# Four fused layers on one core: stage barriers replaced by single waits, a masked convolution moved to TensorE, slice statistics merged

## The chip, the cores and the metric

The kernel runs on one core of a Trainium2 chip. The core has a matrix engine (TensorE, PE in the rows; its weight loads are PEld), a vector engine (VectorE, DVE), an activation engine (ScalarE, ACT), GpSimd (POOL) and a queue engine that starts transfers (SyncE, SP). Each engine runs its own program in the order in which it is written; engines meet at semaphores. The metric is the time of one execution on the device, in microseconds (us); less is better. Before the change the median of three runs is 10407.27 us.

## The reference

The input x is 8 images of 192 channels by 48 by 48, f32. Four layers follow one another; only layer 0 couples distant rows in order.

```python
# layer 0: gated depthwise 3x3 convolution, selective scan over the 2304 tokens, gate, projection
xin, z = split(in_proj(x)); u = silu(depthwise3x3(xin))
h = exp(delta * A) * h + (delta * u) * B;  y = (h * C).sum(states) + u * D      # 16 states, 384 channels
x = x + instance_norm(fuse(out_proj(layernorm(y) * silu(z))))
# layer 1: a 3x3 convolution whose weights depend on the image; the mask leaves 4 taps:
#          the row above (3 taps) and the pixel to the left
wt = (relu(bn(mean(x) @ w1.T)) @ w2.T + b2) * MASK
x = depthwise3x3(x, wt) + bias
# layer 2: layer norm, 2D FFT, a 2-16-2 MLP on each (re, im), inverse FFT; then layer norm and MLP 192-768-192
x = x + ifft2(fc2(gelu(fc1(fft2(layernorm(x)))))).real
x = x + mlp2(gelu(mlp1(layernorm(x))))
# layer 3: layer norm, 4x4 windows mixed by a 16-unit sedenion product, projection; layer norm and MLP
x = x + proj(gelu(reverse_window(window(layernorm(x)) @ sedenion_weight)))
x = x + fc2(gelu(fc1(layernorm(x))))
```

## The kernel before

**Two streams.** Layer 0 of an image is cut into 6 pieces of 8 pixel rows (384 tokens). Layers 1 to 3 of an image ("later") are cut into 6 slices. While slice n of image b runs, layer 0 scans a piece of image b+1 beside it, finishes the piece before and prepares the piece after. One such pair is a *block* (`together`); the engines meet at its end. There is an opening that runs layer 0 of image 0 alone (8 blocks), a loop body of 6 slices that runs six times, then one image whose last slice has no scan beside it, and the last image with later alone. Seven images thus have scan pieces beside them, one has none.

**A piece of the scan** has 24 steps; in each VectorE multiplies delta*u by B (L661), runs two scans (L681, one for each of two states) and multiplies by C (L666), ScalarE makes the decays (L622) and TensorE sums the products over the states (L714). `prepare` projects the next piece (L493), convolves it (on VectorE L572 and L575, partly on TensorE L505: in slices listed in CONV_ON_PE one third of it goes to TensorE) and makes delta; `finish` normalizes, gates and projects the piece before (L740 to L816).

**The slices of later** (UNITS and CUTS): slice 0 has `norm_conv` (instance norm, and layer 1 with its taps), `token_major` (48 transposes, L955, with copies L963 and statistics) and `rows` (layer norm, row FFT, store, load back), then 3 of 13 `freq` steps; slice 1 has 7 `freq`; slice 2 has the last 3, `rows_inv` (store of the last sums L1316, load L1336, product L1346, addition L1354), `norm_2` and 2 of 6 `mlp` chunks; slice 3 has 4 `mlp`, `norm_3`, the forward sedenion transform, the products and the inverse transform (L1383); slice 4 has 16 corrections (L1501) and `project` (L1533, L1544, L1554); slice 5 has `norm_4` and 6 `mlp_out` chunks with the stores of the output.

**What sets the order.** Every program is a generator that yields a due number between 0 and 1 ahead of each piece of work. `merged` interleaves the programs of a block on each engine by that number, and what results is the fixed order of the engine's instructions. The stages of a slice get parts of the range from SHARES. A due number decides order alone: an instruction that has to wait holds all that stand behind it on its engine.

**Stage ends.** `in_sequence` strings stages together. Between two stages each engine drains, adds one to a semaphore and waits until all engines of the sequence have done so:

```python
yield starts[n + 1]
eng.drain().then_inc(through, 1)
eng.wait_ge(through, len(names) * (n + 1))      # L166
```

There are 17 of these in an image. They also stand in the scan stream's in-order programs, so that scan work behind one waits as well. SP waits in them too, and some of its stages end in a wait for a landing (the stored residual, the sedenion weights).

**Layer 1's convolution.** ScalarE writes the first tap (L914, two instructions of 2304 elements), VectorE adds the other three (L885 four times, L889 four times on half rows, the result in column-major `x2t`).

**Statistics.** Layer norms work on slices [96, 192] (96 positions, 192 channels). For each of the 24 slices `bn_stats` (L978) writes 6 numbers, for the even and the odd elements apart, and `bn_aggr` (L980) makes mean and variance of them. Four layer norms make 96 of each per image.

**Sums of the frequencies.** Of the 13 `freq` steps each leaves a sum in PSUM that VectorE copies (L1282).

## Time and profile before

| | |
|---|---|
| median of 3 runs | 10407.27 us (10406.65 to 10412.92) |
| profiled execution | 10396.91 us, span in the trace 10395.1 us |
| busy | PE 7952.0 us (76%), DVE 6986.6 (67%), ACT 4745.7 (46%), POOL 1093.2 (11%) |
| granted TensorE clock, mean of the span | 0.865 |
| an image's six slices in the steady state | 1253.1 us |

The rows below name groups of instructions as line, engine, operation, written tile <- read tiles, with partitions x elements. Idle time stands with what ended it: "<-DVE scan_work L666" is an end of that instruction, "<-DMA residual_scratch" a landing, "<-DVEq L166" or "<-SPq L166" the sequencer of that engine at L166, which is the barrier between two stages. In a row of windows the columns are the stretch in us from the span's start, its length, and for each engine the busy time and (x) the instructions, then the granted TensorE clock (1 is 2.4 GHz, 0.5 is 1.2 GHz), the DMA engines' share and GB/s. A product of f32 appears as two instructions. The busy time of an engine counts rows that overlap a little, and a matmul's duration is its latency: in a stream they start closer together than that.

### The profile page before, as it was taken

The numbers are of one execution on the slowest core, as the hardware profiler recorded it, in microseconds if no ns is written. First come the engines' busy times: TensorE is split into PE (matmuls) and PEld (weight loads), VectorE is DVE, ScalarE is ACT, GpSimd is POOL, SyncE is SP. The second block draws the span as 40 slices with busy tenths as digits, with TensorE's granted clock in tenths as the row PEclk, the third lists the DMA queues.
The fourth block names the chain that finished last, engine by engine and source line by source line (L and its number), as shares of the span: only waits on it lengthen the run. The fifth ranks groups of instructions, "written<-read, shape, count | busy, mean of one in ns | idle before, by whom it ended". The sixth has DMA issues, their size and how long they took to land. (4 is left out here: it accounts for less than half of the span.)

```text
span 10395.1 us, 85393 instructions
## 1 busy us (share of the span) xinstructions
PE 7952.0 (76%) x29672; PEld 4983.6 (48%) x29672; DVE 6986.6 (67%) x10379; ACT 4745.7 (46%) x7471; POOL 1093.2 (11%) x1262
## 2 busy tenths in 40 slices
PE   4665877868778697786877778787777868779678
PEld 2332444634456344553445534464445644447357
DVE  6998667675676766776667676776676766674232
ACT  2444653446434474254743456434554346533321
POOL 1221001111011110111101001011010110010000
PEclk7887988979889798897988889888888889889888
DMA  2222112121121211212112211112111121121110
GB/s 79 64 64 62 51 43 60 42 59 47 43 58 45 62 46 36 63 44 63 46 41 59 56 48 50 47 51 55 47 48 55 42 55 51 43 58 29 31 36 17
DMA packets 195349, 518.83 MB, mean 50 GB/s; under 512 B 16078, under 2 KB 75098, under 8 KB 189114
## 3 DMA queue, kind: packets, MB, share of 16 engines
q1 hardware_dynamic: 194906, 513.20, 18.1%
q8 instruction: 245, 4.01, 0.2%
q14 instruction: 198, 1.62, 0.1%
HBM read 435.28 MB, written 77.86 MB: 49 GB/s over the span
## 5 line engine op out<-in xcount | busy, mean ns | idle before, releaser
L714 PE MATMUL psum<-scan_work,ident 128*128 128x384 f32 x4608 | 2092.5, 584 | 1225.8 <-DVE scan_work L666 1172.8
L681 DVE TENSOR_TENSOR_SCAN scan_work<-decay,state,scan_work 128x384 f32<-128x384 f32 x2304 | 2213.7, 1001 | 16.0 <-PEq L166 13.4
L714 PEld LDWEIGHTS psum<-scan_work,ident 128*128 128x128 f32 x4608 | 961.0, 222 | 2079.2 <-DVE scan_work L666 1473.0
L706 POOL COPY state<-scan_work 128x2 f32<-128x2 f32 x1152 | 1045.4, 907 | 7904.6 <-DVE scan_work L681 7768.1
L622 ACT ACTIVATE decay<-delta,A 128x384 f32<-128x384 f32 x2304 | 1227.2, 603 | 1337.1 <-DVE scan_work L681 821.3
L661 DVE TENSOR_TENSOR scan_work<-delta_u,b_and_c 128x768 f32<-128x768 f32 x1152 | 1081.3, 939 | 334.7 <-DMA arena<-in_x 182.7
L666 DVE TENSOR_TENSOR scan_work<-scan_work,b_and_c 128x768 f32<-128x768 f32 x1152 | 1097.2, 952 | 167.9 <-PEq L166 105.7
L1265 PE MATMUL psum<-arena,fc_idft 128*96 128x368 f32 (+1 forms) x2400 | 962.3, 484 | 148.3 <-ACT arena L1275 140.8
L1251 PE MATMUL psum<-arena,dft_fc 96*128 96x368 f32 (+1 forms) x2400 | 957.8, 484 | 34.8 <-PEq L183 19.3
L1275 ACT ACTIVATE arena<-psum,fc1b 128x368 f32<-128x368 f32 (+1 forms) x1200 | 654.5, 567 | 607.3 <-PE psum L1251 591.3
L1501 PEld LDWEIGHTS psum<-arena 96*96 96x96 f32 x6016 | 759.8, 164 | 103.5 <-issue 75.9
L1501 PE MATMUL psum<-arena 96*96 96x144 f32 x6016 | 779.9, 288 | 34.5 <-PEq L183 34.0
L1141 DVE TENSOR_TENSOR arena<-psum,arena 96x192 f32<-96x192 f32 x384 | 133.6, 348 | 933.1 <-PE psum L1115 933.1
L1282 DVE COPY arena<-psum 96x368 f32<-96x368 f32 (+1 forms) x104 | 56.0, 538 | 940.7 <-PE psum L1265 940.7
L1251 PEld LDWEIGHTS psum<-arena,dft_fc 96*128 96x128 f32 x2400 | 458.6, 193 | 387.3 <-issue 73.1
L1265 PEld LDWEIGHTS psum<-arena,fc_idft 128*96 128x96 f32 x2400 | 377.7, 164 | 541.4 <-ACT arena L1275 272.1
L575 DVE SCALAR_TENSOR_TENSOR u<-conv_in,conv_w,u 128x384 f32<-128x384 f32 x976 | 563.0, 603 | 3.7 <-DVEq L166 2.7
L1102 PE MATMUL psum<-arena,f 96*128 96x384 f32 x1152 | 421.4, 511 | 60.0 <-ACT arena L1133 53.6
L622 ACT ACT_TABLE_LOAD x351 | 450.3, 1283 | 19.2 <-DVE scan_work L681 10.1
L1102 PE MATMUL psum<-arena,m 96*128 96x384 f32 x1152 | 416.7, 512 | 23.0 <-ACT arena L1133 11.6
L1383 DVE TENSOR_TENSOR arena<-arena 96x1152 f32<-96x1152 f32 x256 | 332.6, 1344 | 113.6 <-ACT arena L1460 67.7
L1115 PE MATMUL psum<-f,arena 128*96 128x192 f32 x2304 | 404.7, 333 | 0.0
(155 smaller groups left out, 9536.8 us busy)
## 6 DMA issues: line engine op xcount, KB each, us to landing
b_and_c<-bc_scratch SPq DMA_DIRECT2D x384, 768.0 KB, 5.1
arena<-w_hat_scratch SPq DMA_DIRECT2D x8, 2304.0 KB, 12.9
arena<-w_minus_scratch SPq DMA_DIRECT2D x40, 432.0 KB, 4.1
fused_scratch<-gates SPq DMA_DIRECT2D x48, 288.0 KB, 2.9
arena<-fused_scratch SPq DMA_DIRECT2D x8, 1728.0 KB, 11.1
arena<-in_x SPq DMA_DIRECT2D x8, 1728.0 KB, 18.1
spec_in_scratch<-arena SPq DMA_DIRECT2D x48, 288.0 KB, 3.5
arena<-spec_out_scratch SPq DMA_DIRECT2D x16, 864.0 KB, 10.4
```

The source lines that it names most:

```text
L575: nc.vector.scalar_tensor_tensor(acc, src, wt, acc, ALU.mult, ALU.add).then_inc(conv, 1)
L622: nc.scalar.activation(k.a[:, n % DEEP, sub, :], of.delta[:, m, :], ACT.Exp, scale=k.A[:, at:at + 1]).then_inc(sem, 1)
L661: nc.vector.tensor_tensor(k.hw[:, n % 3, :, :], piece.du[:, m, :].unsqueeze(1).to_broadcast([128, 2, TT]), k.bc[:, p % 2, 0, :, :], ALU.mu ...
L666: nc.vector.tensor_tensor(k.hw[:, n % 3, :, :], k.hw[:, n % 3, :, :], k.bc[:, (n // ND) % 2, 1, :, :], ALU.mult).then_inc(times_c, 1)
L681: nc.vector.tensor_tensor_scan(k.hw[:, n % 3, sub, :], k.a[:, n % DEEP, sub, :], k.hw[:, n % 3, sub, :], k.state[:, at:at + 1], ALU.mult, ...
L706: nc.gpsimd.tensor_copy(k.state[:, m * NS + 2 * p:m * NS + 2 * p + 2], k.hw[:, n % 3, :, TT - 1]).then_inc(kept, 1)
L714: last = nc.tensor.matmul(piece.acc[m][:, 0:TT], k.t["ident"][:], k.hw[:, n % 3, sub, :], start=p == 0 and sub == 0, stop=p == NS // 2 - 1 ...
L1102: last = nc.tensor.matmul(k.P[:, n % 2, 0:Q], t[w1][:, kc, m * 128:m * 128 + 128], src[:, kc, 4 * (begin + j):4 * (begin + j) + 4, :].rear ...
L1251: nc.tensor.matmul(k.P[:, n % 3, 0:cols], k.G[:, s, g * 128:g * 128 + 128], k.Rb[:, c0:c0 + cols], start=True, stop=True).then_inc(hid_mm, 1)
L1265: nc.tensor.matmul(k.P[0:96, 3, 0:cols], k.V[:, s, g, :], k.fh[:, n % NB, 0:cols], start=(s == 0 and g == 0), stop=(s == ns - 1 and g == G ...
L1275: nc.scalar.activation(k.fh[:, n % NB, 0:cols], k.P[:, n % 3, 0:cols], ACT.Gelu, bias=k.t["fc1b"][:, 0:1]).then_inc(gel, 1)
L1501: last = nc.tensor.matmul(k.P[0:96, n % 4, q * NW:q * NW + NW], k.wsed[:, kc, i ^ kk, mo * 96:mo * 96 + 96], k.cw[:, kc, i, :], start=m == ...
```

## The change

1. `in_sequence` is replaced by `spread`, which yields the same kind of due numbers without drains and barriers. What a stage needs from an earlier one is a wait for that one producer, taken from a dictionary `ready` (`after(eng, ready, ...)`) or named outright. SP no longer waits at stage ends for landings. All positions are set anew: SHARES, SIDE (for the scan's side work), LAG (adds a little to VectorE's due numbers of later) and BEND (bends the scan's due numbers).
2. Layer 1's convolution goes from VectorE and ScalarE to TensorE: for each channel half and tap ScalarE makes a diagonal 96x96 matrix of the tap's weights (8 in all), TensorE adds up four products for each of 12 groups of 384 columns (48 products, 96 instructions) in PSUM, ScalarE writes each group to `x2t` with the bias, transposed; the 48 transposes to token-major and their copies follow group by group. A product reads pieces of 4 adjacent columns in each of 2 halves and 48 rows.
3. `bn_aggr` is dropped; six small operations [96, 24] ahead of each layer norm merge the even and odd statistics of all 24 slices at once, and ScalarE's square root waits for them.
4. ScalarE makes the copies of the frequency sums, two steps later than VectorE did.
5. CONV_ON_PE is (0,) and not (0, 3): in slice 3 the third of the depthwise convolution goes back to VectorE (9 more instructions like L575 there).

```diff
-    def in_sequence(self, shares, *stages):
...
+    def spread(self, shares, *stages):
...
             def steps(eng):
                 for n, st in enumerate(stages):
                     if name in st:
                         for due in st[name](eng):
                             yield starts[n] + (starts[n + 1] - starts[n]) * due
-                    if n + 1 < len(stages):
-                        yield starts[n + 1]
-                        eng.drain().then_inc(through, 1)
-                        eng.wait_ge(through, len(names) * (n + 1))
...
-        for tap, (dy, dx) in ((1, (0, 1)), (2, (0, 2)), (3, (1, 0))):
...
-                    nc.vector.scalar_tensor_tensor(dst, src, wt, dst, ALU.mult, ALU.add).then_inc(conv, 1)
...
+            for tap in range(4):
+                nc.scalar.activation(k.tap_diag[:, mo, tap, :], k.t["ident"][0:96, 0:96], ACT.Copy,
+                                     scale=k.wts[:, mo * 4 + tap:mo * 4 + tap + 1]).then_inc(diagonals, 1)
...
+        for g, (n, mo) in enumerate(groups):
+            yield g / END
+            if g == 0:
+                after(pe, before, "border", "summed_x", "diagonals")
+            if g >= 2:
+                pe.wait_ge(evacuated, g - 1)
+            for tap in range(4):
+                dy, dx = divmod(tap, 3)
+                cols = k.x1p[:, mo, dy:dy + H, dx:dx + 2 * WH].rearrange("p h (a w) -> p h a w", a=2)[:, :, :, 4 * n:4 * n + 4]
+                last = nc.tensor.matmul(k.P[0:96, g % 2, 0:Q].rearrange("p (h a w) -> p h a w", a=2, w=4),
+                                        k.tap_diag[:, mo, tap, :], cols, start=tap == 0, stop=tap == 3)
...
-    k.nc.vector.bn_aggr(k.mv[:, w, :], k.st[:, w * 6:w * 6 + 6]).then_inc(stat, 1)
...
+        nc.vector.tensor_tensor(apart, even[:, 1, :], odd[:, 1, :], ALU.subtract).then_inc(merge, 1)
+        nc.vector.tensor_tensor(mean, even[:, 1, :], odd[:, 1, :], ALU.add).then_inc(merge, 1)
+        nc.vector.tensor_tensor(spread, even[:, 2, :], odd[:, 2, :], ALU.add).then_inc(merge, 1)
...
     def scalar(act):
         yield 0
-        nc.scalar.activation(k.rs[:], k.mv[:, :, 1], ACT.Sqrt, bias=k.eps[0:96, :]).then_inc(root, 1)
+        act.wait_ge(merge, 6)
+        nc.scalar.activation(k.rs[:], k.rs[:], ACT.Sqrt, bias=k.eps[0:96, :], scale=1.0 / C).then_inc(root, 1)
...
-        yield 1
-        sp.wait_ge(stored, 16)
...
-            nc.vector.tensor_copy(k.spec[:, c0:c0 + cols], k.P[0:96, 3, 0:cols]).then_inc(got, 1)
+            if n - 2 in last_step:
+                summed(last_step[n - 2])
...
-SHARES = ((0, 40, 8, 22, 30, 0),
...
+SHARES = ((9.6, 24.8, 6.9, 34.6, 34.8, 0),
...
+LAG = (0.035, 0.003, 0.026, 0.04, 0.059, 0.006)
+BEND = (0.21, 0, 0.21, -0.32, -0.06, 0.37)
...
-CONV_ON_PE = (0, 3)
+CONV_ON_PE = (0,)
...
-    return k.in_sequence(SHARES[n], *later)
+    return k.bent(0, k.spread(SHARES[n], *later), LAG[n])
```

**VectorE in slice 0, layer 1's convolution and the first statistics.** Before: two half-row taps (L889), scan work, the last gating of the piece before (L784), and behind the transposes the statistics L978, each with its L980.

```order
L889 SCALAR_TENSOR_TENSOR arena<-arena,tap_weights 96x48x24 x2
L681 SCALAR_TENSOR_TENSOR scan_work<-decay,state,scan_work 128x384 x2
L784 TENSOR_TENSOR scan_y<-scan_y,gates 128x384
L889 SCALAR_TENSOR_TENSOR arena<-arena,tap_weights 96x48x24 x2
L661 TENSOR_TENSOR scan_work<-delta_u,b_and_c 128x768
L666 TENSOR_TENSOR scan_work<-scan_work,b_and_c 128x768
L681 SCALAR_TENSOR_TENSOR scan_work<-decay,state,scan_work 128x384 x2
L661 TENSOR_TENSOR scan_work<-delta_u,b_and_c 128x768
L978 BN_STATS bn_parts<-arena 96x6
L980 BN_AGGR mean_var<-bn_parts 96x2
```

After, the same place. L1032 is `bn_stats`, L1081 to L1088 are the merge, L700, L705 and L720 are the scan's L661, L666 and L681.

```order
L1032 BN_STATS bn_parts<-arena 96x6 x4
L700 TENSOR_TENSOR scan_work<-delta_u,b_and_c 128x768
L1032 BN_STATS bn_parts<-arena 96x6 x6
L705 TENSOR_TENSOR scan_work<-scan_work,b_and_c 128x768
L1032 BN_STATS bn_parts<-arena 96x6 x4
L720 SCALAR_TENSOR_TENSOR scan_work<-decay,state,scan_work 128x384 x2
L1032 BN_STATS bn_parts<-arena 96x6 x10
L1081 TENSOR_TENSOR mean_var<-bn_parts 96x24
L1082 TENSOR_TENSOR mean_var<-bn_parts 96x24
L1083 TENSOR_TENSOR rstd_tok<-bn_parts 96x24
L1085 TENSOR_TENSOR mean_var<-mean_var 96x24
```

The taps are gone; statistics follow scan steps directly, without an operation behind each, and the merge stands behind the last.

**TensorE in slice 0, from the projection's gate to the transposes.** Before, L714 are the scan's sums, L762 is `finish`, L955 the transposes, L753 and L493 projections.

```order
L753 MATMUL psum<-x_piece,w_in 128x384 x4
L714 MATMUL psum<-scan_work,ident 128x384 x8
L762 MATMUL psum<-scan_y,w_out_fuse 96x384 x3
L714 MATMUL psum<-scan_work,ident 128x384 x2
L955 MATMUL psum<-ident,arena 96x96 x4
L762 MATMUL psum<-scan_y,w_out_fuse 96x384 x3
L955 MATMUL psum<-ident,arena 96x96 x12
L714 MATMUL psum<-scan_work,ident 128x384 x2
L955 MATMUL psum<-ident,arena 96x96 x24
```

After, from the gate's projections (L792) on: L753 is now the scan's sums, L995 the diagonal products (two instructions each in the trace), L982 the transposes.

```order
L753 MATMUL psum<-scan_work,ident 128x384 x4
L995 MATMUL psum<-arena 96x384 x16
L982 MATMUL psum<-ident,arena 96x96 x8
L995 MATMUL psum<-arena 96x384 x8
L982 MATMUL psum<-ident,arena 96x96 x8
L995 MATMUL psum<-arena 96x384 x8
L982 MATMUL psum<-ident,arena 96x96 x8
L995 MATMUL psum<-arena 96x384 x8
L982 MATMUL psum<-ident,arena 96x96 x8
L995 MATMUL psum<-arena 96x384 x4
L753 MATMUL psum<-scan_work,ident 128x384 x2
L995 MATMUL psum<-arena 96x384 x4
```

Before, the sums of four scan steps stood ahead of the transposes, and more among them. After, 44 of the 48 products and 32 of the 48 transposes stand together with no sum of the scan between them.

**TensorE in slice 2, from the last frequency products to the inverse row FFT.** Before: L1251 and L1265 are the frequency MLP's two products, L762 is `finish`, L493 the projection, L1346 the inverse row FFT.

```order
L1251 MATMUL psum<-arena,dft_fc 128x384
L1265 MATMUL psum<-arena,fc_idft 96x384 x2
L714 MATMUL psum<-scan_work,ident 128x384 x2
L1265 MATMUL psum<-arena,fc_idft 96x384
L762 MATMUL psum<-scan_y,w_out_fuse 96x384 x3
L714 MATMUL psum<-scan_work,ident 128x384 x2
L762 MATMUL psum<-scan_y,w_out_fuse 96x384 x3
L714 MATMUL psum<-scan_work,ident 128x384 x2
L493 MATMUL psum<-x_piece,w_in 128x384 x2
L714 MATMUL psum<-scan_work,ident 128x384 x2
L1346 MATMUL psum<-arena,row_i 96x384 x2
```

After: L1329 and L1344 are the frequency products, L786 and L792 the statistics and gate of `finish`, L1437 the inverse row FFT.

```order
L786 MATMUL psum<-gates,ones_over_di 128x384
L1329 MATMUL psum<-arena,dft_fc 128x384
L1344 MATMUL psum<-arena,fc_idft 96x384
L1329 MATMUL psum<-arena,dft_fc 128x384
L1344 MATMUL psum<-arena,fc_idft 96x384 x3
L753 MATMUL psum<-scan_work,ident 128x384 x2
L792 MATMUL psum<-x_piece,w_in 128x384 x4
L753 MATMUL psum<-scan_work,ident 128x384 x2
L792 MATMUL psum<-x_piece,w_in 128x384 x2
L753 MATMUL psum<-scan_work,ident 128x384 x2
L1437 MATMUL psum<-arena,row_i 96x384 x4
```

`finish`'s projection (L762, now L801) has moved from ahead of the inverse row FFT to behind it, and the gate's (L792) ahead of it; the two projections of the next piece that stood among the inverse products are no longer there.

## Rows read from the trace of the kernel before

**Rows 1.** Windows view: six slices of one steady image (columns: section above).

```profile
2175.00:2416.00 241.00, 150.19 (x410) 75.53 (x410) 167.59 (x245) 109.88 (x165) 25.27 (x28) 0.78 0.24 60
2416.00:2599.00 183.00, 165.75 (x492) 87.61 (x492) 116.04 (x145) 133.66 (x198) 21.27 (x25) 0.97 0.17 44
2599.00:2811.90 212.90, 159.17 (x492) 90.72 (x492) 147.93 (x255) 105.07 (x158) 15.35 (x25) 0.86 0.17 44
2811.90:3047.40 235.50, 162.43 (x638) 106.70 (x638) 172.03 (x239) 88.86 (x154) 30.11 (x26) 0.84 0.21 57
3047.40:3230.70 183.30, 169.42 (x1004) 138.07 (x1004) 134.40 (x222) 66.50 (x119) 22.49 (x27) 0.96 0.17 49
3230.70:3428.10 197.40, 167.87 (x636) 112.27 (x636) 131.06 (x191) 103.78 (x153) 22.70 (x26) 0.91 0.15 45
```

**Rows 2.** Windows view: slice 0 of the last image.

```profile
9627.90:9781.90 154.00, 69.36 (x236) 40.82 (x236) 60.80 (x116) 48.43 (x72) 0.57 (x3) 0.70 0.21 49
```

**Rows 3.** Waits view, slice 0: engine, awaited, us in total, times, longest.

```profile
PE psum L714 <- DVE scan_work L666: 62.3, 12, 17.8
...
DVE scan_work L661 <- DMA arena<-in_x: 26.9, 1, 26.9
```

**Rows 4.** Timeline by line, slices 0 and 2: ns min/median/max, first, last start.

```profile
L955 PE MATMUL psum<-ident,arena x48: 243/246/396, 2277.1 to 2297.9; 96*96 96x96 f32 x48
...
L1251 PE MATMUL psum<-arena,dft_fc x72: 470/472/577, 2349.5 to 2411.5; 96*128 96x368 f32 x72
...
L1282 DVE COPY arena<-psum x3: 535/538/554, 2624.3 to 2668.3; 96x368 f32<-96x368 f32 x2, 96x384 f32<-96x384 f32 x1
...
L1346 PE MATMUL psum<-arena,row_i x24: 486/486/954, 2689.3 to 2714.3; 96*96 96x384 f32 x24
```

**Rows 5.** Waits view, slice 2.

```profile
DVE arena L1141 <- PE psum L1115: 24.6, 5, 17.0
```

**Rows 6.** Waits view, slice 3.

```profile
DVE arena L1141 <- PE psum L1115: 38.7, 11, 14.2
...
DVE arena L1383 <- SPq L166: 6.0, 1, 6.0
```

**Rows 7.** Waits view, slice 4.

```profile
DVE scan_work L666 <- PEq L166: 8.3, 1, 8.3
```

**Rows 8.** Waits view, slice 5.

```profile
DVE scan_work L666 <- PEq L166: 7.2, 2, 5.8
```

**Rows 9.** Lines view, VectorE: busy us, mean ns, idle before, releasers.

```profile
L681 DVE TENSOR_TENSOR_SCAN scan_work<-decay,state,scan_work 128x384 f32<-128x384 f32 x2304 | 2213.7, 1001 | 16.0 <-PEq L166 13.4
L666 DVE TENSOR_TENSOR scan_work<-scan_work,b_and_c 128x768 f32<-128x768 f32 x1152 | 1097.2, 952 | 167.9 <-PEq L166 105.7 <-SPq L166 22.1 <-DVEq L166 4.3
L661 DVE TENSOR_TENSOR scan_work<-delta_u,b_and_c 128x768 f32<-128x768 f32 x1152 | 1081.3, 939 | 334.7 <-DMA arena<-in_x 182.7 <-PE psum L714 75.4 <-PEq L183 46.9
L575 DVE SCALAR_TENSOR_TENSOR u<-conv_in,conv_w,u 128x384 f32<-128x384 f32 x976 | 563.0, 603 | 3.7 <-DVEq L166 2.7 <-PEq L166 0.7
...
L980 DVE BATCH_NORM_AGGREGATE mean_var<-bn_parts 96x2 f32<-96x6 f32 x768 | 136.7, 178 | 26.3
...
L885 DVE SCALAR_TENSOR_TENSOR arena<-arena,tap_weights 96x2304 f32<-96x2304 f32 x32 | 83.0, 2603 | 2.4 <-ACT arena L914 2.4
...
L889 DVE SCALAR_TENSOR_TENSOR arena<-arena,tap_weights 96x1152 f32<-96x1152 f32 x32 | 67.4, 2192 | 0.0
...
L1282 DVE COPY arena<-psum 96x368 f32<-96x368 f32 (+1 forms) x104 | 56.0, 538 | 940.7 <-PE psum L1265 940.7
```

**Rows 10.** Chain that ended last, last slice: start us, us, work.

```profile
10321.87 7.74 PE psum L1102 x24
```

**Rows 11.** View of line L714: ns min/median/max.

```profile
L714 PE MATMUL psum<-scan_work,ident x4608: 483/486/1009, 96.1 to 9487.7; 128*128 128x384 f32 x192
```

**Rows 12.** Lines view: ScalarE copy; TensorE depthwise convolution of layer 0.

```profile
L1203 ACT ACTIVATE arena<-psum 96x384 f32<-96x384 f32 x96 | 46.7, 486 | 160.4 <-PE psum L1196 160.4
...
L505 PE MATMUL psum<-conv_in,conv_diagonals 128*128 128x384 f32 x396 | 185.4, 580 | 43.7 <-SPq L166 34.8 <-ACT conv_in L533 8.8
```

294 lines of the change are left out of this document (186 added, 108 removed).

## The prediction

> **What bounds the kernel now.** I read the windows of one steady image first, then the waits of each slice, then single lines. The windows [rows 1] give the six slices 241.0, 183.0, 212.9, 235.5, 183.3 and 197.4 us, 1253.1 us together. No engine fills them: TensorE is busy for 974.8 us of it, VectorE for 869.1, ScalarE for 607.8 (sums of the column). The slices differ, though. In slices 1, 4 and 5 TensorE is busy for 165.75 of 183.0, 169.42 of 183.3 and 167.87 of 197.4 us at granted clocks of 0.91 to 0.97; there it is the bound. In slices 0, 2 and 3 both engines idle by turns: TensorE for 91, 54 and 73 us, VectorE for 73, 65 and 63 us. The waits say why. In slice 0 VectorE stands 26.9 us at the start, until the image has landed, and TensorE then waits 62.3 us for the scan's products [rows 3]. In slices 2 and 3 VectorE waits 24.6 and 38.7 us for the second products of the MLP [rows 5, 6]. Barriers are what ended 6.0, 8.3 and 7.2 us of VectorE's waits in slices 3, 4 and 5 [rows 6 to 8]. So the loss is mostly order: one engine is given a long stretch that only it can do while the other's work stands behind. A change of order and of work between these two engines has idle time of some 60 us in three slices to win, and 15 to 30 us in the others.
>
> **The work that moves, per image** (counts of the whole run divided by 8).
> - Taps off VectorE: L885 83.0 us and L889 67.4 [rows 9], 150.4 / 8 = 18.8 us.
> - `bn_aggr`: busy 136.7 and idle before it 26.3 us [rows 9], 163 / 8 = 20.4 us. The merge adds 24 small operations. Between L980's 178 ns and L1282's 538 ns [rows 9] they cost 4.3 to 12.9 us; they have 24 elements, so I stay near the low end and take 6.
> - Sums of frequencies: 56.0 / 8 = 7.0 us leave VectorE [rows 9]. ScalarE gets 13 copies at 486 ns [rows 12], 6.3 us; it is busy for 133.66 of 183.0 us in its fullest slice [rows 1], where 7 of them (3.4 us) fit. Uncovered they would cost the 3.4.
> - Convolution of layer 0 in slice 3: 9 times 603 ns [rows 9], 5.4 us to VectorE.
> - VectorE in all: -18.8 - 20.4 + 6 - 7.0 + 5.4 = -34.8 us.
> - Diagonal products: 96 instructions of 384 columns. TensorE in a stream at full clock does 24 such in 7.74 us [rows 10], 0.3225 us each, so 31.0 us. Alone one takes 486 ns at full and 1009 at the lower clock [rows 11], so 46.7 and 96.9 us. I take the stream, since four products run on without a wait and the next group has its own bank. With 48 transposes at 246 ns [rows 4], 11.8 us, the stage is 40 to 45 us. Slice 3's 9 products back on VectorE take 18 instructions, 5.8 us, off TensorE: 25 us more in all.
> - ScalarE's 12 copies out of PSUM: 486 ns [rows 12] if strided writing costs nothing, times 1.68 (below) if it does: 5.8 to 9.8 us, beside TensorE. The 8 diagonals cost at most as much each, 3.9 us, ahead of the first product.
>
> **Slice by slice.** A scan step on VectorE is L661 + L666 + 2 L681 = 939 + 952 + 2002 ns = 3.9 us [rows 9].
> - *Slice 0, -15.* VectorE's wait for the image now stands behind four L661, two L666, six L681 and three small additions, 13 us of work that the 26.9 us hide [rows 3]. Four scan steps (15.6 us) and the taps (18.8 us) leave the way to the convolution. Before, the transposes start 102 us into the slice (2277.1 - 2175.0) [rows 4]; 102 - 13 - 18.8 - 15.6 gives 55, with the diagonals I say 60. The convolution then takes 40 to 45 us, and `rows` starts at 104 to 108 where it was at 124. `rows` up to the first frequency product keeps its 50 us (2349.5 less 2299), the frequencies their 66.5 [rows 1, 4]: 224 to 226. The sums of the scan stand behind the convolution on TensorE, so VectorE starves there for some 20 us; the end of the slice has room for that. 226.
> - *Slice 1, -4.* TensorE-bound; a barrier and two changes of ScalarE's function go.
> - *Slice 2, -25.* The last sum is copied 69.3 us into the slice and the first inverse product starts 90.3 us into it [rows 4]; the store and load between, 21 us, stay. The order puts 8 and not 12 scan steps, and none of `finish`'s projection, ahead of it: 17 us sooner. From there the slice took 122.6 us. VectorE's 24.6 us of waits at its end [rows 5] now have the four scan steps (15.6 us) to fill them, and 32 `bn_aggr` (6.8 us) and three barriers go: 114. So 73 + 114 = 187.
> - *Slice 3, -22.* The residual's landing held 6.0 us [rows 6]. Scan steps stand where VectorE waited 38.7 us for the MLP [rows 6]; I give back half, 19. 16 `bn_aggr` (3.4 us) go, 5.4 + 1.5 us come. -22.
> - *Slice 4, -7.* The barrier's 8.3 us [rows 7], less a new wait of `project` for each correction.
> - *Slice 5, -13.* The barrier's 7.2 us [rows 8], and an MLP that starts about 6 us sooner since its norm has no drain ahead; TensorE's idle 29.5 us [rows 1] can shrink by that.
>
> Sum -86 us per image. Six passes of the loop 516, the image before the last (no scan in its slice 5) 76. In the last image nothing runs beside: its slice 0 of 154.0 us [rows 2] gets about 13 us longer, since the convolution on a TensorE that has idled replaces shorter work on VectorE, and its other slices lose about 18 us of barriers, residual wait and `bn_aggr`: -5. The opening loses 2. Together -599. The profiled execution took 10396.9 us; 10396.9 - 599 = 9798. The median stands 10.4 us above it, so **9810 us, 5.8% faster**.
>
> **Rivals.**
> - *A smaller gain, about 10,080.* Only the barriers' own idle time comes back (6.0 + 8.3 + 7.2 us) and VectorE's 34.8 us of work in the share in which VectorE is busy, 0.69: 45 us per image, 330 in all. For it: TensorE, which gets 25 us more, is the bound in half of the slices, and waits go from one row to another when order changes. Against it: slices 0, 2 and 3 have over 60 us of idle time on both engines.
> - *No change.* The barriers only collect waits that the producers impose anyway, and the new waits take the rest: the four square roots on ScalarE now wait for the merge, and the decays of the scan stand behind them. At 5 us each that is 20 us per image, as much as the barriers' 21.5; the work taken off VectorE would have to lie wholly beside TensorE's. About 10,400. Against it: the 13 us of slice 0 and the 17 us of slice 2 hang on no barrier.
> - *Slower.* The diagonal products read pieces of 4 columns and are slow. No row has such a read on TensorE: L505 reads pieces of 48 and takes 580 ns in the mean [rows 12], inside the 483 to 1009 of L714 on a contiguous tile [rows 11]. On VectorE, half rows of 24 written with a stride (L889) take 2192 ns for 1152 elements, whole ones (L885) 2603 for 2304 [rows 9]: 1.90 against 1.13 ns per element, a ratio of 1.68. At 1.68 and the lower clock (a factor of 1009 / 483 [rows 11]) an instruction takes 1.13 us, the 96 take 109 us and not 31, and with the scan's sums queued behind, all 78 us lie on the path: 8 times 78 = 620, which gives 10,430, 0.2% slower. It decides from 1.1 us per instruction on. Either factor alone costs 21 or 34 us per image, and 9980 or 10,080 remains. For it: slice 0 has the lowest granted clock, 0.78 [rows 1].
>
> By the Trainium skill, page Advanced Engine Details and Errata, section Memory Cachelines, SBUF is read in lines of 16 bytes, a line should be hit at least twice, and an access that changes lines each time pays a penalty; a piece of four f32 is 16 bytes, mostly across two lines, so it speaks for this last rival. It gives no size for the penalty, and no row here shows it on TensorE.
>
> **How the numbers follow.** About 0.2% (20 us) is what a measurement of this kernel can tell from no change. The forecast, from 9570 to 10,000, gets 0.66; its low end is TensorE as busy in all slices as now in 1, 4 and 5 (503.0 of 563.7 us, 0.89 [rows 1]): (974.8 + 25) / 0.89 = 1123 us per image, and half of slice 2's 21 us for store and load on top, 1134, which is 119 less, seven times. The smaller gain, 10,000 to 10,380, gets 0.25, no change 0.03, slower 0.06. The range 9570 to 10,150 takes in the first and half of the second. Faster 0.91, same 0.03, slower 0.06.
>
> **What would show it.** Right: slice 0 near 226 us with its diagonal products near 0.32 us apart and the convolution started about 60 us in; the first inverse product of slice 2 about 73 us in; slice 3 near 213 us, without the 6.0 us on SP; VectorE's waits for L1115's products about halved; no rows of `bn_aggr` beyond the 16 of the instance norm; steady images near 1167 us. Wrong: products over 0.6 us apart, or VectorE standing in slice 0 for over 30 us behind TensorE; ScalarE's square roots ended by the merge after long waits; slices 2 and 3 as long as before with the same idle time under another name.

## The result and the profile after

The changed kernel takes 9557.6 us in the median of three runs (9547.3 to 9574.9), 0.9184 of the time before, 95% interval 0.9162 to 0.9206. The forecast was 9810 us with a range of 9570 to 10,150: the direction is right, and the gain is 250 us larger than forecast. The median lies 12 us below the range's low end, less than the 28 us over which the three runs spread. In the profiled execution (span 9555.7 us) TensorE is busy for 82% and VectorE for 70%, 76% and 67% before.

The windows of one steady image of the changed kernel, columns as in [rows 1]:

```profile
2045.70:2272.20 226.50, 171.88 (x506) 88.65 (x506) 145.08 (x216) 116.90 (x185) 21.82 (x28) 0.87 0.26 64
2272.20:2450.60 178.40, 162.04 (x492) 86.55 (x492) 112.98 (x138) 134.21 (x202) 16.09 (x25) 0.99 0.17 45
2450.60:2629.10 178.50, 155.55 (x492) 89.25 (x492) 141.46 (x226) 94.74 (x152) 19.76 (x25) 0.88 0.20 52
2629.10:2829.80 200.70, 145.01 (x620) 101.64 (x620) 174.64 (x238) 91.15 (x156) 24.08 (x26) 0.86 0.24 67
2829.80:2999.40 169.60, 163.98 (x1004) 136.93 (x1004) 132.06 (x198) 63.71 (x117) 19.96 (x27) 0.98 0.19 52
2999.40:3176.90 177.50, 156.66 (x636) 108.17 (x636) 132.12 (x197) 98.00 (x149) 22.99 (x26) 0.95 0.16 50
```

An image takes 1131.2 us where it took 1253.1. Slices 0 and 1 are where the forecast put them (226 and 179). Slices 2 to 5 take 178.5, 200.7, 169.6 and 177.5; the forecast had 188, 213, 176 and 184. All of the surplus lies there, 36 us per image. TensorE's columns tell that two things fell: its idle time (length less busy) in these four slices went from 170 to 105 us, and its busy time from 658.9 to 621.2 us, of which only 5.8 us is the convolution that left slice 3.

Starts by line, first to last, for slice 0 (two rows) and slice 2, answering to [rows 4]:

```profile
L995 PE MATMUL psum<-arena x96: 491/494/572, 2107.9 to 2145.2; 96*96 96x384 f32 x96
...
L1329 PE MATMUL psum<-arena,dft_fc x72: 470/472/821, 2200.4 to 2265.9; 96*128 96x368 f32 x72
...
L1353 ACT ACTIVATE arena<-psum x3: 472/472/486, 2475.4 to 2503.4; 96x368 f32<-96x368 f32 x2, 96x384 f32<-96x384 f32 x1
...
L1437 PE MATMUL psum<-arena,row_i x24: 483/486/847, 2518.9 to 2533.2; 96*96 96x384 f32 x24
```

The diagonal products start 62.2 us into slice 0 (forecast 60), the first frequency product 154.7 us into it (154 to 158). In slice 2 the last sum starts 52.8 us into the slice (forecast 52), the first inverse product 68.3 us (forecast 73).

In the changed kernel the MLP's second product is L1189 and the addition that waits for it L1217 (L1115 and L1141 before); L753 are the scan's sums, L700 and L705 its first and last product on VectorE.

Waits of slice 2, then of slice 3, answering to [rows 5] and [rows 6]:

```profile
DVE scan_work L700 <- PE psum L753: 18.0, 6, 5.7
...
DVE arena L1217 <- PE psum L1189: 6.2, 4, 3.8
```

```profile
DVE scan_work L700 <- PE psum L753: 13.4, 6, 4.0
...
DVE arena L1217 <- PE psum L1189: 5.4, 4, 2.9
```

VectorE waited 24.6 and 38.7 us for the MLP's second products; it now waits 6.2 and 5.4. What it waits for instead are the scan's own sums (L753), which it needs in order to write its next products: 18.0 and 13.4 us, where slice 3 had 6.8 before and slice 2 none. So the wait for the MLP is largely exchanged in slice 2 and not in slice 3. In slice 5 VectorE still waits 33.8 us for these products (36.7 before).

The last image, its slice 0 and the sum, and the sum before, answering to [rows 2]:

```profile
8792.20:8959.50 167.30, 106.34 (x332) 55.59 (x332) 38.33 (x87) 57.37 (x93) 0.57 (x3) 0.76 0.19 45
...
sum 763.30, PE 610.42 PEld 442.78 DVE 176.13 ACT 213.04 POOL 0.57; mean PE 101.74 PEld 73.80 DVE 29.35 ACT 35.51 POOL 0.09
```

```profile
sum 767.20, PE 578.30 PEld 429.60 DVE 211.89 ACT 197.77 POOL 0.57; mean PE 96.38 PEld 71.60 DVE 35.32 ACT 32.96 POOL 0.09
```

Slice 0 there got 13.3 us longer, the whole 3.9 us shorter: the forecast had 13 and 5. Groups by line, the MLP's addition before and then four of the changed kernel:

```profile
L1141 DVE TENSOR_TENSOR arena<-psum,arena 96x192 f32<-96x192 f32 x384 | 133.6, 348 | 933.1 <-PE psum L1115 933.1
```

```profile
L700 DVE TENSOR_TENSOR scan_work<-delta_u,b_and_c 128x768 f32<-128x768 f32 x1152 | 1089.5, 946 | 814.4 <-PE psum L753 633.9 <-PEq L220 150.2 <-issue 22.4
...
L1217 DVE TENSOR_TENSOR arena<-psum,arena 96x192 f32<-96x192 f32 x384 | 132.9, 346 | 559.9 <-PE psum L1189 559.0
...
L1081 DVE TENSOR_TENSOR mean_var<-bn_parts 96x24 f32<-96x24 f32 x32 | 6.0, 186 | 1.2 <-PEq L220 0.6
...
L1013 ACT ACTIVATE arena<-psum,vec 96x384 f32<-96x384 f32 x96 | 88.6, 923 | 153.0 <-PE psum L995 153.0
```

Beside [rows 9]: the scan's first product (L700, before L661) now waits 633.9 us for the scan's sums, where it was 75.4; L1217 (before L1141) waits 559.9 us, 933.1 before. VectorE's largest idle group before, 940.7 us in front of the copies of the frequency sums (L1282 [rows 9]; 34.9 of it in the slice 0 and 25.3 in the slice 2 of [rows 1]), is gone with these copies; ScalarE, which makes them two steps later, waits 34.5 us for them (L1353). The forecast counted only their 7.0 us of work per image. One operation of the merge takes 186 ns; 24 of them are 4.5 us (forecast 6). ScalarE's copy out of the convolution (L1013) takes 923 ns, above the 486 to 816 bounded for it; it lies beside TensorE.

### The profile page after: what moved, and what is told of

Same layout as the page of the kernel before. It is cut to its first block and busy times, and to the rows that moved or that the text cites. A ratio compares the mean times of both kernels' runs of the same rounds, so it can differ in the third digit from the quotient of the medians.

```text
span 9555.7 us, 85286 instructions
## 1 busy us (share of the span) xinstructions
PE 7845.0 (82%) x30314; PEld 4979.6 (52%) x30314; DVE 6736.8 (70%) x9698; ACT 4709.8 (49%) x7615; POOL 1029.4 (11%) x1262
## 5 line engine op out<-in xcount | busy, mean ns | idle before, releaser
L753 PE MATMUL psum<-scan_work,ident 128*128 128x384 f32 x4608 | 1920.7, 544 | 550.1 <-DVE scan_work L705 549.6
L720 DVE TENSOR_TENSOR_SCAN scan_work<-decay,state,scan_work 128x384 f32<-128x384 f32 x2304 | 2208.1, 999 | 2.4
L745 POOL COPY state<-scan_work 128x2 f32<-128x2 f32 x1152 | 1003.7, 871 | 7302.9 <-DVE scan_work L720 7302.9
L700 DVE TENSOR_TENSOR scan_work<-delta_u,b_and_c 128x768 f32<-128x768 f32 x1152 | 1089.5, 946 | 814.4 <-PE psum L753 633.9
L753 PEld LDWEIGHTS psum<-scan_work,ident 128*128 128x128 f32 x4608 | 915.0, 209 | 1273.6 <-DVE scan_work L705 744.0
L661 ACT ACTIVATE decay<-delta,A 128x384 f32<-128x384 f32 x2304 | 1226.8, 603 | 686.5 <-DVE scan_work L720 445.4
L705 DVE TENSOR_TENSOR scan_work<-scan_work,b_and_c 128x768 f32<-128x768 f32 x1152 | 1098.3, 953 | 104.5 <-DMA arena<-in_x 71.1
L1344 PE MATMUL psum<-arena,fc_idft 128*96 128x368 f32 (+1 forms) x2400 | 962.7, 485 | 102.0 <-ACT arena L1361 84.7
L1329 PE MATMUL psum<-arena,dft_fc 96*128 96x368 f32 (+1 forms) x2400 | 979.4, 494 | 69.9 <-PEq L220 61.3
L1598 PEld LDWEIGHTS psum<-arena 96*96 96x96 f32 x6016 | 757.8, 164 | 117.2 <-issue 94.2
L1598 PE MATMUL psum<-arena 96*96 96x144 f32 x6016 | 780.9, 287 | 37.7 <-PEq L220 37.7
L1329 PEld LDWEIGHTS psum<-arena,dft_fc 96*128 96x128 f32 x2400 | 468.3, 198 | 428.3 <-issue 132.1
L1344 PEld LDWEIGHTS psum<-arena,fc_idft 128*96 128x96 f32 x2400 | 382.2, 165 | 493.1 <-ACT arena L1361 215.6
L614 DVE SCALAR_TENSOR_TENSOR u<-conv_in,conv_w,u 128x384 f32<-128x384 f32 x1032 | 589.4, 604 | 0.1
L1217 DVE TENSOR_TENSOR arena<-psum,arena 96x192 f32<-96x192 f32 x384 | 132.9, 346 | 559.9 <-PE psum L1189 559.0
L1189 PE MATMUL psum<-m,arena 128*96 128x192 f32 x2304 | 403.9, 333 | 8.7 <-DVE arena L1217 8.7
L1189 PEld LDWEIGHTS psum<-m,arena 128*96 128x96 f32 x2304 | 380.8, 167 | 47.6 <-issue 34.8
L1189 PE MATMUL psum<-f,arena 128*96 128x192 f32 x2304 | 395.6, 327 | 3.1 <-DVE arena L1217 3.1
```

The costliest lines, as they stand in the source:

```text
L661: nc.scalar.activation(k.a[:, n % DEEP, sub, :], of.delta[:, m, :], ACT.Exp, scale=k.A[:, at:at + 1]).then_inc(sem, 1)
L700: nc.vector.tensor_tensor(k.hw[:, n % 3, :, :], piece.du[:, m, :].unsqueeze(1).to_broadcast([128, 2, TT]), k.bc[:, p % 2, 0, :, :], ALU.mu ...
L705: nc.vector.tensor_tensor(k.hw[:, n % 3, :, :], k.hw[:, n % 3, :, :], k.bc[:, (n // ND) % 2, 1, :, :], ALU.mult).then_inc(times_c, 1)
L720: nc.vector.tensor_tensor_scan(k.hw[:, n % 3, sub, :], k.a[:, n % DEEP, sub, :], k.hw[:, n % 3, sub, :], k.state[:, at:at + 1], ALU.mult, ...
L745: nc.gpsimd.tensor_copy(k.state[:, m * NS + 2 * p:m * NS + 2 * p + 2], k.hw[:, n % 3, :, TT - 1]).then_inc(kept, 1)
L753: last = nc.tensor.matmul(piece.acc[m][:, 0:TT], k.t["ident"][:], k.hw[:, n % 3, sub, :], start=p == 0 and sub == 0, stop=p == NS // 2 - 1 ...
```

## The experiments

Times are medians; each ratio is to runs of the kernel before on the same chip.

### Barriers and positions

The first run puts drains and barriers back, with LAG at 0. (At the new LAG a barrier on one engine would stand behind scan work that waits for another engine behind its barrier.) One barrier, of the side work in slice 0, is left out for want of a semaphore, and SP's waits for landings at stage ends aren't put back.

```diff
     def spread(self, shares, *stages):
...
+                    if n + 1 < len(stages):
+                        yield starts[n + 1]
+                        eng.drain().then_inc(through, 1)
+                        eng.wait_ge(through, len(names) * (n + 1))
...
-LAG = (0.035, 0.003, 0.026, 0.04, 0.059, 0.006)
+LAG = (0,) * 6
```

> The changed kernel with drains and barriers put back at the stage ends (the new positions stay, but for the small lag of VectorE, set to 0). Two theories of why slices 2 to 5 gained 103 us per image and not the 67 forecast. Order theory: all of it is idle time that the new order fills; then the barriers give back their own idle time only, some 20 to 35 us per image as in the kernel before, about 9720 to 9800, and TensorE's busy time and granted clock stay as in the changed kernel. Clock theory: about 30 us of it is the granted clock, which rises when TensorE idles less; then TensorE's granted clock falls with the barriers, its busy time in slices 2 to 5 rises by 10 us or more from 621 us beside the idle time, and the time is 9800 to 9950.

9989 us, ratio 0.9599 (0.9583 to 0.9615).

The second has the positions of before and no barriers, the third the positions and the barriers of before (with the first run's edit of `spread` besides the one shown).

```diff
-SHARES = ((9.6, 24.8, 6.9, 34.6, 34.8, 0),
...
+SHARES = ((0, 40, 8, 22, 30, 0),
...
+LAG = (0,) * 6
+BEND = (0,) * 6
+SIDE = ((0, 45, 50, 5),) * 6
```

> The changed kernel with the positions of before (shares, side work, no bend, no lag), single waits kept. The forecast put the positions at some 13 us in slice 0, 16 in slice 2 and 19 in slice 3, 48 us per image: 9557 plus 7 times 48, about 9890. Order theory: that, with TensorE's busy time as in the changed kernel. Clock theory: TensorE's idle time in slices 2 and 3 brings the clock down too, so 9950 to 10,050. A third possibility, that positions count for little and the barriers for all: below 9650.

10,349 us, ratio 0.9944 (0.9928 to 0.9961).

> Positions and barriers of before, with the convolution on TensorE, the merged statistics, ScalarE's copies and slice 3's convolution on VectorE: what the parts of the change do without the order. By the forecast VectorE's 34.8 us less of work count where VectorE is busy, 24 us per image, and the convolution on TensorE gives slice 0 little: about 10,200. If the parts alone carry the change: below 9900. If they are lost behind barriers: 10,350 or more.

10,426 us, ratio 1.0019 (1.0009 to 1.0028). The convolution, the merge and the copies together gain nothing where the order is the old one. The first two are slower than every theory had them, the second by 300 us; the third fits its last case. TensorE's busy time in slices 2 to 5, which the theories ask for, is 644.3 us with barriers and LAG 0, 640.6 with LAG 0 alone (a run below), 648.4 with the old positions and 621.2 in the changed kernel: it falls with the positions and hardly with the barriers. The waits of slice 3 in the run with old positions and no barriers:

```profile
PE psum L753 <- DVE scan_work L705: 52.8, 10, 8.9
DVE arena L1217 <- PE psum L1189: 40.9, 11, 14.2
```

These are the waits of before (38.7 for L1115's products [rows 6], and TensorE's for the scan's products), with no barrier left in the program; TensorE's was 40.7 us before. The barriers did not make them; the order does. Over the whole run the largest wait of TensorE, for the scan's products, shows the same: before, with the old positions and no barriers, and in the changed kernel.

```profile
L714 PE MATMUL psum<-scan_work,ident 128*128 128x384 f32 x4608 | 2092.5, 584 | 1225.8 <-DVE scan_work L666 1172.8
```

```profile
L753 PE MATMUL psum<-scan_work,ident 128*128 128x384 f32 x4608 | 2075.8, 580 | 1201.6 <-DVE scan_work L705 1199.9
```

```profile
L753 PE MATMUL psum<-scan_work,ident 128*128 128x384 f32 x4608 | 1920.7, 544 | 550.1 <-DVE scan_work L705 549.6
```

With every part of the change but the positions TensorE stands idle there as long as before (1201.6 us against 1225.8); the positions take 651 us off this wait, where in time they are worth 791 us.

The settings one by one: LAG at 0, then BEND too, then SIDE too; and the old SHARES with LAG at 0.

> The positions are worth 791 us (10,349 with those of before, 9558 with the new ones, single waits in both). This run sets only LAG to 0: VectorE's work of layers 1 to 3 stands up to 6% of a slice earlier, ahead of more scan steps. If VectorE then waits in front of products of TensorE that are not there yet, with scan steps behind it, as in the kernel before (theory: lag is the main thing), 9750 to 9900, most in slices 3 and 4 where the lag is largest. If the shares carry it: below 9620.

9778 us, ratio 0.9387 (0.9371 to 0.9402).

> LAG and BEND at 0. The bend moves scan steps by up to 5 to 9% of a slice (later in slices 0, 2 and 5, earlier in slice 3). If shares and side carry the gain, below 9700; if the bend is as strong as the lag, another 100 to 200 us above the run with LAG at 0, in slices 0, 2, 3 and 5 and none in slices 1 and 4.

9945 us, ratio 0.9556 (0.9540 to 0.9572).

> LAG and BEND at 0 and the side work (finish and prepare) at its old shares; only SHARES are new. Beside the run with the old shares too (10,349) this gives what the shares alone are worth. The forecast named scan steps, finish and the start of the convolution as what moves in slices 0 and 2: by that SHARES alone should be worth 100 to 300 us, so 10,050 to 10,250.

10,058 us, ratio 0.9665 (0.9649 to 0.9681).

> The old SHARES and LAG 0 with the new bend and side work: the same corner from the other side. If the settings add up, this and the run with only the new shares lie together as far from 10,349 as the run with LAG at 0 does. If the numbers only work together (each stage placed against the others), both are near 10,300.

10,295 us, ratio 0.9886 (0.9870 to 0.9903). So from 9558: LAG 220, BEND 167, SIDE 113, SHARES 291, and at the end 10,349. They don't simply add: from the other side SHARES are worth 517 (10,295 less 9778) and BEND and SIDE together 54. The times of the first three of these four runs fell where one of their cases had them, the fourth in neither. Where the time would go was missed: LAG at 0 costs most in slices 0 and 2 (9.4 and 9.9 us) and not in 3 and 4 (4.7 and 7.6), and without the bend slice 2 gets 3.1 us shorter.

The settings move a second thing, which no run takes apart. The trace has a row ACT_TABLE_LOAD, 1.283 us each, where ScalarE loads another function. There are 1061 such loads before and with the old positions, and 957 in the changed kernel. With LAG at 0 there are 957 too, so the lag's 220 us have nothing to do with them. With BEND at 0 there are 52 more, and with the old SIDE 44 more, 67 and 56 us of ScalarE's time: of the 167 and 113 us of these two settings a part can be fewer loads.

One image's slices in us, of the windows of each run:

| | 0 | 1 | 2 | 3 | 4 | 5 | sum |
|---|---|---|---|---|---|---|---|
| before | 241.0 | 183.0 | 212.9 | 235.5 | 183.3 | 197.4 | 1253.1 |
| old positions, barriers | 253.5 | 183.5 | 212.5 | 233.5 | 176.7 | 196.8 | 1256.5 |
| old positions | 249.4 | 184.7 | 209.7 | 231.6 | 176.6 | 198.0 | 1250.0 |
| LAG 0, barriers | 243.1 | 182.1 | 197.4 | 211.9 | 177.3 | 183.0 | 1194.8 |
| LAG 0 | 235.9 | 181.5 | 188.4 | 205.4 | 177.2 | 181.6 | 1170.0 |
| changed kernel | 226.5 | 178.4 | 178.5 | 200.7 | 169.6 | 177.5 | 1131.2 |

Barriers cost 6 to 9 us in slices 0, 2 and 3 (rows four and five) and next to nothing in slices 4 and 5, and the granted clock of no slice differs by more than 0.02 between the two runs. The window of slice 2, with barriers and without:

```profile
2533.30:2730.70 197.40, 159.23 (x492) 89.75 (x492) 141.54 (x226) 95.22 (x152) 18.49 (x25) 0.86 0.18 47
```

```profile
2486.90:2675.30 188.40, 156.81 (x492) 89.76 (x492) 141.79 (x226) 95.06 (x152) 18.74 (x25) 0.87 0.19 50
```

Slice 4 is a plain case of what LAG does. VectorE's wait for the corrections' products (L1501 before, L1598 after), first before, then with LAG at 0, then in the changed kernel:

```profile
DVE arena L1510 <- PE psum L1501: 26.6, 9, 4.8
```

```profile
DVE arena L1607 <- PE psum L1598: 37.9, 9, 8.8
```

```profile
DVE arena L1607 <- PE psum L1598: 4.4, 2, 3.3
```

In the changed order each subtraction stands behind more scan steps, and its products are there when VectorE comes to it.

Half and 1.25 times the lag:

> The changed kernel with half of each LAG. LAG 0 costs 220 us, spread over all slices. If VectorE's work of layers 1 to 3 only has to stand behind enough scan steps to find its products ready (a matter of degree), half of the lag gives about half: 9650 to 9690. If one or two exact places decide, either 9560 or 9750.

9610 us, ratio 0.9234 (0.9220 to 0.9248).

> The changed kernel with 1.25 times each LAG. VectorE's waits for products are down to 5 to 6 us in slices 2 and 3 but 34 us in slice 5. If later is still better: 9500 to 9540. If the lag stands at its best place, later work of VectorE holds TensorE and ScalarE instead: 9560 to 9650.

9648.5 us, ratio 0.9265 (0.9251 to 0.9279). Half the lag gives three quarters of the gain, in none of its cases, and a quarter more loses 91 us, at the end of its last case. Of the four settings tried the kernel's is the best, and what lies between changes by degrees: TensorE's wait for the scan's products over the run is 949.3 us with LAG at 0, 644.1 with half, 550.1 in the changed kernel and 553.7 with 1.25 times. With 1.25 times the lag, slices 0, 2 and 3:

```profile
2059.70:2296.70 237.00, 172.36 (x506) 88.59 (x506) 145.55 (x216) 117.09 (x185) 16.95 (x28) 0.85 0.26 62
2478.30:2652.10 173.80, 149.40 (x492) 85.77 (x492) 141.37 (x226) 95.04 (x152) 18.02 (x25) 0.90 0.21 54
2652.10:2861.50 209.40, 145.56 (x620) 102.21 (x620) 174.79 (x238) 91.13 (x156) 26.58 (x26) 0.85 0.23 65
```

Slice 0 loses 10.5 us and slice 3 8.7. Waits of others for VectorE grew there: ScalarE's in slice 0 from 19.2 to 23.9 us (L917 for L894), TensorE's longest for the scan's products from 7.7 to 20.0, and in slice 3 TensorE's for the sedenion transform from 14.5 to 17.4 (L1547 for L1474). That fits work of VectorE that now comes too late, but these don't add up to the loss. That slice 2 is shorter here is taken up below.

### The other parts, one undone at a time

Layer 1's convolution on VectorE again, as in the kernel before but without barriers:

```diff
-SHARES = ((9.6, 24.8, 6.9, 34.6, 34.8, 0),
+SHARES = ((6, 37, 8, 22, 30, 0),
...
+        for tap, (dy, dx) in ((1, (0, 1)), (2, (0, 2)), (3, (1, 0))):
...
-        yield .8
-        act.wait_ge(taps, 1)
...
-            for tap in range(4):
-                nc.scalar.activation(k.tap_diag[:, mo, tap, :], k.t["ident"][0:96, 0:96], ACT.Copy,
```

> The changed kernel with layer 1's convolution back on VectorE and ScalarE as before (slice 0 gets shares of 6, 37, 8, 22, 30, near those of before; all other settings are new). The forecast priced the move at 15 us in slice 0 together with the order there and the last image's slice 0 at 13 us more: slice 0 at 235 to 245 us instead of 227 and the last one near 154, so 9557 + 7 x 13 - 13, about 9630. With the old positions the parts of the change together gave nothing (10,426 against 10,407), slice 0 even 253 us against 241: if the move itself is a loss, this run is faster than 9540.

9624 us, ratio 0.9253 (0.9239 to 0.9267). Slice 0 of a steady image and the sum of the last image:

```profile
2059.30:2295.10 235.80, 150.90 (x410) 77.10 (x410) 162.53 (x224) 111.10 (x168) 19.43 (x28) 0.79 0.25 62
...
sum 749.50, PE 578.37 PEld 429.79 DVE 194.82 ACT 205.47 POOL 0.57; mean PE 96.40 PEld 71.63 DVE 32.47 ACT 34.24 POOL 0.09
```

9 us more in slice 0 (235.8 against 226.5) and 14 less in the last image: as forecast. The move pays beside scan steps at the new positions and costs where none run beside. Scan steps alone don't make it pay: with the old positions slice 0 takes 249.4 us, with barriers 253.5, and before the move 241.0.

An aggregate behind each statistic:

```diff
+    dve.wait_ge(stat, 2 * n + 1)
+    k.nc.vector.bn_aggr(k.mv[:, :, w], k.st[:, w * 6:w * 6 + 6]).then_inc(stat, 1)
...
-        nc.vector.tensor_tensor(apart, even[:, 1, :], odd[:, 1, :], ALU.subtract).then_inc(merge, 1)
```

> The changed kernel with an aggregate behind each of the 96 statistics and no merge. Forecast: VectorE gets 20.4 - 6 = 14 us of work per image. Where VectorE is the one that others wait for (slice 3, parts of 0 and 2) it counts: 5 to 10 us per image, 9595 to 9640; if VectorE's idle time hides it, 9557 within 20.

9589.5 us, ratio 0.9214 (0.9200 to 0.9228), 32 us more, a little under the forecast's case. VectorE's busy time rose by 11.5 us per image (14 forecast). Slices 3 and 4:

```profile
2638.80:2839.50 200.70, 145.11 (x620) 101.67 (x620) 176.63 (x248) 91.15 (x156) 24.65 (x26) 0.86 0.25 67
2839.50:3012.00 172.50, 164.90 (x1004) 135.80 (x1004) 134.52 (x222) 63.74 (x117) 18.78 (x27) 0.98 0.19 52
```

Slice 3, where VectorE is busiest, is unchanged: it isn't bound by the sum of VectorE's work. The next run says so too:

```diff
-CONV_ON_PE = (0,)
+CONV_ON_PE = (0, 3)
```

> The changed kernel with a third of layer 0's convolution in slice 3 on TensorE again (18 instructions, 5.8 us there; 5.4 us off VectorE). In slice 3 of the changed kernel VectorE is busy for 174.6 of 200.7 us and TensorE for 145.0. If VectorE is the bound there: 4 to 5 us less per image, about 9525. If the order is what holds it, within 20 us of 9557 or above.

9559.6 us, ratio 0.9184 (0.9172 to 0.9197). Slice 3 and slice 4:

```profile
2627.10:2828.30 201.20, 152.77 (x638) 105.03 (x638) 170.13 (x229) 91.15 (x156) 20.47 (x26) 0.87 0.24 67
2828.30:3000.80 172.50, 166.92 (x1004) 139.20 (x1004) 132.09 (x198) 63.73 (x117) 19.32 (x27) 0.96 0.18 52
```

VectorE has 4.5 us less to do in slice 3 than in the changed kernel, and the slice takes 201.2 us and not 200.7. Slice 4, in which nothing differs from the changed kernel here, takes the same 172.5 us as in the run with aggregates, at clocks of 0.96 and 0.98: those 3 us are not the aggregates' either. They come up again below. What is left are 3.1 us in slice 0 (229.6), which takes 230.1 us in the run with idle products in slice 5 below, where nothing of it changed. So the 32 us are an upper bound for the aggregates.

ScalarE's copies of the frequency sums were put back on VectorE in no run: what they are worth at the new positions is not shown.

### What the diagonal products cost

Products that read 384 columns in a row:

```diff
-                cols = k.x1p[:, mo, dy:dy + H, dx:dx + 2 * WH].rearrange("p h (a w) -> p h a w", a=2)[:, :, :, 4 * n:4 * n + 4]
-                last = nc.tensor.matmul(k.P[0:96, g % 2, 0:Q].rearrange("p (h a w) -> p h a w", a=2, w=4),
+                cols = k.x1p[:, mo, :, :].rearrange("p h w -> p (h w)")[:, Q * n + 50 * dy + dx:Q * n + 50 * dy + dx + Q]
+                last = nc.tensor.matmul(k.P[0:96, g % 2, 0:Q],
...
```

> The diagonal products of the changed kernel read 384 columns in a row instead of pieces of 4 (the convolution's values are then wrong; all else is the same). In the changed kernel 16 of them take 5.78 us, 0.352 us from start to start, while the scan's sums beside them have 0.323. If the pieces of 4 cost that 9%, 16 take 5.3 us here and slice 0 gets some 3 us shorter; if not, 5.78 again.

9534.3 us, a single run; slice 0 takes 224.0 us, 2.5 less. The timeline of 16 instructions (8 products), in the changed kernel and then here (start, us, work):

```profile
2119.82 5.78 PE L995 MATMUL psum<-arena 96*96 96x384 f32 x16
```

```profile
2122.48 5.33 PE L995 MATMUL psum<-arena 96*96 96x384 f32 x16
```

5.78 against 5.33 us: the pieces of 4 columns cost 0.03 us per instruction, 9%, or 2.7 us per image. The Trainium skill, page Advanced Engine Details and Errata, section Memory Cachelines, has a penalty for accesses that change lines each time, and gives no size. The sign here agrees; that lines are the reason isn't shown, since no run changes the lines and keeps the pieces.

Every product made twice:

```diff
-            for tap in range(4):
+            for tap in (0, 1, 2, 3, 0, 1, 2, 3):
```

> Each of the 48 diagonal products is made twice (96 instructions more per image, 34 us at 0.352 us each; results equal). This puts on the path what the forecast's slower rival feared: products of twice the price. If TensorE's whole stretch is on slice 0's path, slice 0 gets 34 us longer, 9557 + 8 x 34, about 9830; if the slice has room behind it, 15 to 25 us, about 9700.

9830 us, ratio 0.9442 (0.9428 to 0.9457). Slice 0:

```profile
2077.90:2339.00 261.10, 205.86 (x602) 104.38 (x602) 145.17 (x216) 117.11 (x185) 21.81 (x28) 0.88 0.23 56
```

34.6 us longer (261.1 against 226.5), all of the 34 us that were added. The stretch lies wholly on the path, as the forecast's slower rival had it; what it had wrong is the price, 0.352 us per instruction and not 1.1.

### The granted clock

Eight idle products at the start of slice 5:

```diff
     def tensor(pe):
+        for n in range(8 if add_bias == F2B else 0):
+            yield .016 * n
+            nc.tensor.matmul(k.P[0:96, 0, 0:Q], k.t["ident"][0:96, 0:96], k.t["f1"][:, 0, 0:Q], start=True, stop=True)
```

> The changed kernel with 8 idle products more (16 instructions, 5.2 us at full clock, results overwritten) at the start of slice 5, where TensorE stands 7.4 us waiting for the norm and the granted clock is 0.55 to 0.84 for 30 us. Order theory: slice 5 keeps its 177 us or gets up to 5 longer. Clock theory: the clock stays up in those 30 us and slice 5 gets 2 to 8 us shorter in spite of the added work.

9554.5 us, ratio 0.9177 (0.9162 to 0.9193). Slice 5:

```profile
3006.50:3183.90 177.40, 160.41 (x652) 109.59 (x652) 132.12 (x197) 98.25 (x149) 23.00 (x26) 0.97 0.18 50
```

The granted clock of the slice rose from 0.95 to 0.97, and its length did not change (177.4 against 177.5).

The last image's convolution on VectorE, the rest as in the changed kernel:

```diff
-        norm_conv=lambda first, end: instance_norm_and_conv(k, b, fused_read, ready),
+        norm_conv=lambda first, end: (instance_norm_and_taps if alone else instance_norm_and_conv)(k, b, fused_read, ready),
```

> The changed kernel, but the last image, which has no scan beside it, makes layer 1's convolution on VectorE and ScalarE as before. With the taps on VectorE the last image took 749.5 us, in the changed kernel 763.3: so 14 us less, about 9543, the fastest of all.

9540 us, ratio 0.9164 (0.9152 to 0.9177); the interval overlaps that of the changed kernel, and the last image is 14 us shorter in the trace. This is the fastest kernel together with the last one below. Its trace shows something else. Slices 2, 4 and 5 of its first steady image, and then of the second; it is one loop, so the instructions are the same:

```profile
1321.20:1494.70 173.50, 148.13 (x492) 85.50 (x492) 141.40 (x226) 94.92 (x152) 20.25 (x25) 0.91 0.20 54
1694.70:1866.00 171.30, 165.61 (x1004) 138.24 (x1004) 132.09 (x198) 63.72 (x117) 19.99 (x27) 0.97 0.18 52
1866.00:2047.60 181.60, 161.42 (x636) 110.43 (x636) 132.14 (x197) 98.17 (x149) 21.24 (x26) 0.92 0.17 49
2453.50:2631.80 178.30, 155.25 (x492) 89.30 (x492) 141.47 (x226) 94.80 (x152) 19.78 (x25) 0.88 0.19 52
2831.80:3001.40 169.60, 162.65 (x1004) 135.90 (x1004) 132.16 (x198) 63.74 (x117) 20.00 (x27) 0.99 0.19 52
3001.40:3178.90 177.50, 157.13 (x636) 108.38 (x636) 132.11 (x197) 98.09 (x149) 23.02 (x26) 0.95 0.17 50
```

In the first, slice 2 takes 173.5 us and slices 4 and 5 take 171.3 and 181.6; in the second 178.3, 169.6 and 177.5, and each time the longer one has the lower granted clock. The same instructions near the end of slice 5 in TensorE's timeline (start, us, work), in the first image and then in the second, and the windows of 7 us around them (L1344 in this kernel is the MLP's second product, L1189 in the changed one):

```profile
2024.59 2.93 PE L753 MATMUL psum<-scan_work,ident 128*128 128x384 f32 x4
2027.31 3.66 PE L1344 MATMUL psum<-f,arena 128*96 128x192 f32 x12
...
3158.46 1.56 PE L753 MATMUL psum<-scan_work,ident 128*128 128x384 f32 x4
3159.85 2.11 PE L1344 MATMUL psum<-f,arena 128*96 128x192 f32 x12
```

```profile
2024.00:2031.00 7.00, 7.00 (x19) 4.55 (x17) 4.91 (x6) 2.20 (x5) 1.02 (x2) 0.54 0.01 2
3157.90:3164.90 7.00, 7.00 (x33) 5.10 (x33) 6.45 (x8) 4.65 (x9) 1.93 (x2) 1.00 0.00 0
```

Four instructions of the scan's sums take 2.93 us in one and 1.56 in the other: a short stretch at nearly the lower of the two levels (0.54, the second 1.00) that falls into this place in one image and not in the other. Over the slice the same 636 instructions keep TensorE busy for 161.42 and 157.13 us, 4.3 us apart, as much as the slice's length differs. So a slice can differ by 4 us with work and order unchanged, and its granted clock with it. What puts the stretch there in one image and not in the next isn't shown.

Slice 2 with a lag of 0.033 on top of this:

> The run with the last image's convolution on VectorE (9540), and in slice 2 a lag of 0.033 instead of 0.026. With 1.25 times all lags slice 2 took 173.8 us and with half of them 174.6, against 178.5 in the changed kernel. If a slice's lag acts on that slice alone: seven times 4.7 us less, 9505 to 9515. If slice 3 pays for it: about 9540.

9542.8 us, ratio 0.9163 (0.9151 to 0.9176). Slices 2, 4 and 5:

```profile
2450.60:2625.10 174.50, 150.79 (x492) 87.24 (x492) 141.56 (x226) 95.02 (x152) 19.13 (x25) 0.90 0.20 54
2825.20:2996.50 171.30, 165.63 (x1004) 138.24 (x1004) 132.07 (x198) 63.73 (x117) 20.00 (x27) 0.97 0.19 52
2996.50:3178.40 181.90, 161.44 (x636) 110.42 (x636) 132.24 (x197) 98.18 (x149) 22.12 (x26) 0.92 0.17 49
```

Every steady image of this run has about the lengths of the first image above. Slice 2 is shorter, slices 4 and 5 give it back with no instruction changed. The time is that of the second case, but not for its reason: slice 3, at 200.1 us, pays nothing. With the lag unchanged the first image above has a slice 2 of 173.5 us too, so the shorter slice 2 of the two lag runs need not be a better place for VectorE's work.

The same with the eight idle products in slice 5:

> The run before (9543; slice 2 with a lag of 0.033, last image's convolution on VectorE) with the 8 idle products at the start of slice 5. In that run slice 2 is 4 us shorter, but slices 4 and 5, whose instructions and order are those of the changed kernel, take 171.4 and 181.6 us at granted clocks of 0.97 and 0.92, against 169.6 and 177.5 at 0.98 and 0.95. If the clock is what lengthens slice 5, work at its start, where TensorE stands idle, keeps it up there and slice 5 returns to 177: 9510 to 9520. If not, 9543 or a little more.

9539.3 us, ratio 0.9160 (0.9147 to 0.9172). The clock of slice 5 rose from 0.92 to 0.94, and in five of six images the slice stayed at 181.5 to 182.0 us (in one it took 178.9, at 0.96). Idle products at the slice's start raised its clock and left its length; that they don't reach the stretch near its end, which the timeline above shows, would explain it and isn't shown.

## Why the prediction was right in direction and wrong in size

**Slices 0 and 1, the last image.** Right are the products' start, the stretch of products and transposes (2107.9 to 2148.0, 40 us; forecast 40 to 45), 226.5 and 178.4 us, and 763.3 us in the last image (762). In slice 0 the sum was partly lucky. By the forecast's own terms (60, 40 to 45, 50, 66.5) it is 217 to 222 us, where it said 104 to 108 for the first two and 226 in the end; the frequencies then took 71.8 us (2200.4 to 2272.2) and not 66.5, and that made up most of the difference.

**The step that failed** is the size of the order in slices 2 to 5: -25, -22, -7 and -13 us in the sum, and -34.4, -34.8, -13.7 and -19.9 measured. "Scan steps stand where VectorE waited 38.7 us for the MLP; I give back half, 19": the wait fell to 5.4 us, so 33 came back, of which the wait for the scan's sums took 7 (6.8 to 13.4). With the barrier's and other waits VectorE's idle time in the slice fell from 63.5 to 26.1 us, and slice 3 lost 34.8 us and not 22. In slice 2, "The store and load between, 21 us, stay" was wrong by 5.5 us (52.8 to 68.3, 15.5 us), and the rest took 110.2 us and not 114. In slices 4 and 5 the forecast credited "the barrier's 8.3 us" and "7.2 us", with 6 us more in slice 5 for an MLP that starts sooner, and took TensorE for the bound there. With LAG at 0 barriers are worth 0.1 and 1.4 us in these slices. Slice 4 won 6.6 us with the old positions and barriers already, and 7.6 more by the lag; VectorE's wait for the corrections, 26.6 us before, was in no term of the sum. Slice 5 won nothing without the new positions (198.0) and 20.5 us with them.

**The parts.** By the forecast the order was worth some 48 us per image, barriers and VectorE's saved work the rest. The runs give 119 of 122 us to the positions together with what they make of the other parts: barriers away and the work moved, at the old positions, give 3 us. By the table the barriers are worth 6.5 us per image at the old positions and 24.8 at the new ones with LAG 0. That fits a credit for a removed wait that depends on whether work behind it can go on.

**Prices.** 4.5 us for the merge (6), 0.352 us per instruction of a product (0.3225), 923 ns per copy (486 to 816, beside TensorE), at most 32 us in all for the aggregates (VectorE's 11.5 us per image count for under 5).

**The rivals.** The smaller gain had its mechanism where the positions are old, and there even less than it said. No change is the result of the parts with the old positions and barriers (1.0019); without the barriers it is 0.9944. Its reason, waits that the producers impose anyway, holds there: 40.9 us for the MLP's products in slice 3 with no barrier left. Slower was ruled out by its price, as told.

**The range's low end** came within 12 us of the median, 1134 us per image against 1131.2, but for another reason: it took 1000 us of TensorE's work at a busy share of 0.89. The changed kernel has 955.1 us at 0.84. That is luck.

**What stays open.** TensorE's busy time fell by 32 us per image beyond the work that left slices 2 to 5; in slices 2, 4 and 5, with as many instructions as before (492, 1004, 636), it fell by 3.6, 5.4 and 11.2 us, at granted clocks 0.02 to 0.04 higher. How much of the surplus of 36 us is a higher granted clock, and how much only denser rows, isn't settled: a slice differs by 4 us with the clock at the same order, but two attempts to raise it left the time as it was. How much fewer function loads on ScalarE, ScalarE's copies of the sums and SP's dropped waits give isn't settled either: the positions' 119 us include what the first two do at these positions, and no run undoes the last two alone.

## What to carry to other kernels

Where engines run fixed interleaved orders, the place of each piece of work against the other stream's pieces can be worth more than barriers and operation counts; here positions were worth 791 us, where barriers were worth 78 (10,426 against 10,349) and 211 (9989 against 9778). Look in the waits for an engine that stands in front of a product that is made late, and ask how much ready work stands behind it. When many positions are set anew at once, a sum over the few moves that one can name can miss a good part of it, as it did here; give the range room on that side. A convolution moved to the matrix engine paid here only where the vector engine had other work and an order in which it could do it: undo it where nothing runs beside.

## What the runs showed of the hardware

- Reading pieces of 4 adjacent f32 columns costs an instruction of 384 columns 0.352 us and not 0.323 in a stream (16 of them 5.78 and 5.33 us).
- Writing from PSUM in a transposed order on ScalarE takes 923 ns for 96 x 384 with a bias, where a plain copy takes about 490 and an operation of this shape that reads `vec` too takes 573 (L847). The order of writing wasn't tried apart.
- The same loop body has two sets of slice lengths (173.5, 171.3, 181.6 and 178.3, 169.6, 177.5 us for slices 2, 4 and 5), each with its own granted clocks; a difference of 4 us in one slice was given back two slices later.
- A load of a function on ScalarE (ACT_TABLE_LOAD) takes 1.283 us; the order of the two streams alone changed the number of loads from 1061 to 957.
